# First quarters of x^T and Wv loaded in halves, biases behind them, first four blocks in two passes

**Profile.** One profiled execution on the slowest core, in us unless ns is written; L12 is line 12 of the kernel. 1 busy time (PEld: TensorE's weight loads), 2 busy tenths in 40 slices (PEclk: granted clock), 3 DMA queues, 4 the chain that ended last, 5 costly groups with the idle time before them and its releaser, 6 DMA issues.

```text
span 1828.3 us, 22539 instructions; the slowest of 8 cores (1825.9 to 1828.3 us)
## 1 busy us (share of the span) xinstructions
PE 1798.1 (98%) x8448; PEld 814.5 (45%) x8448; DVE 711.5 (39%) x841; ACT 536.4 (29%) x539; POOL 143.4 (8%) x252
## 2 busy tenths in 40 slices
PE   6999999999999999999999999999999999999997
PEld 2444444444444444434444444444444444444444
DVE  5436777777666666688620000000000030210315
ACT  0135556555555555672211111111110000000001
POOL 3001000000000011010000000000000000000011
PEclk9999999999999999999999999999999999999999
DMA  9934323223253324375876544545544485565776
GB/s 162 161 71 76 61 56 67 55 56 61 59 99 60 53 38 62 57 115 152 230 165 112 81 73 77 79 73 80 75 75 70 75 161 88 95 106 76 156 128 177
DMA packets 70889, 172.45 MB, mean 94 GB/s; under 512 B 22912, under 2 KB 22912, under 8 KB 68480
## 3 DMA queue, kind: packets, MB, share of 16 engines
q0 software_dynamic: 29952, 109.07, 39.4%
q1 hardware_dynamic: 39680, 59.85, 12.6%
q10 hardware_dynamic: 1152, 2.10, 0.5%
HBM read 248.58 MB, written 27.26 MB: 151 GB/s over the span
## 4 chain that ended last, share of the span: by engine, by line
PE 97%; DMA 1%; ACT 1%; DVE 0%; issue 0%; DVEq 0%; POOL 0%; ACTq 0%; POOLq 0%
PE ps L784 24%; PE ps L755 23%; PE ps L469 12%; PE ps L460 12%; PE ps L464 6%; PE ps L607 6%; PE ps L658 6%; PE ps L725 5%; PE ps L744 2%; PE ps L627 1%; PE ps L617 1%; DMA W<-wvc 1%; ACT X L874 0%; PE ps L800 0%; DVE X L1042 0%
## 5 line engine op out<-in xcount | busy, mean ns | idle before, releaser
L755 PE MATMUL ps<-X,W 128*128 128x512 bf16 x1920 | 414.6, 379 | 0.0
L784 PE MATMUL ps<-W,H 128*128 128x512 bf16 x1904 | 412.1, 379 | 0.0
L874 ACT ACTIVATE X<-ps,neg_b 128x1024 bf16<-128x1024 f32 x256 | 284.5, 1112 | 242.1 <-PE ps L658 232.6
L1042 DVE TENSOR_TENSOR X<-X 128x1024 f32<-128x1024 f32 x224 | 274.4, 1225 | 180.1 <-ACT X L874 169.9
L755 PEld LDWEIGHTS ps<-X,W 128*128 128x128 bf16 x1920 | 187.8, 98 | 226.6
L784 PEld LDWEIGHTS ps<-W,H 128*128 128x128 bf16 x1904 | 186.3, 98 | 224.6
L1121 DVE TENSOR_TENSOR X<-ps,bo_bc 128x512 f32<-128x512 f32 x24 | 16.6, 691 | 662.0 <-PE ps L784 660.3
L469 PE MATMUL ps<-W,H 128*128 128x512 bf16 x768 | 188.9, 382 | 15.3 <-DMA W<-wvc 15.3
L917 ACT ACTIVATE H<-ps,b_sb 128x1024 bf16<-128x1024 f32 x64 | 71.3, 1114 | 353.1 <-PE ps L755 347.6
L607 PE MATMUL ps<-X,H 128*128 128x512 bf16 x512 | 152.2, 379 | 2.0 <-ACT X L874 1.7
L658 PE MATMUL ps<-X 128*128 128x512 bf16 x480 | 142.7, 379 | 0.5 <-DVE nprod L986 0.4
(11 more groups left out here) (119 smaller groups left out, 1081.4 us busy)
## 6 DMA issues: line engine op xcount, KB each, us to landing
W<-p1t POOLq DMA_DIRECT2D x62, 512.0 KB, 5.9
W<-p2n POOLq DMA_DIRECT2D x60, 512.0 KB, 8.5
H<-xtc POOLq DMA_DIRECT2D x16, 512.0 KB, 50.7
W<-wqt POOLq DMA_DIRECT2D x16, 512.0 KB, 7.8
xpieces<-xn SPq DMA_DIRECT2D x32, 256.0 KB, 3.9
xbo_scr<-xpieces SPq DMA_DIRECT2D x32, 256.0 KB, 4.3
H<-xbo_scr SPq DMA_DIRECT2D x8, 1024.0 KB, 7.1
x_scr<-H SPq DMA_DIRECT2D x8, 1024.0 KB, 4.9
```

Source lines behind the costliest of these rows:

```text
L755: ins = t.matmul(bank[b0 + c], wslab[ring(ho)][:, half(i, 128)], X[:, i * 1024 + c * 512:i * 1024 + (c + 1) * 512], start=(i == 0), stop=( ...
L784: ins = t.matmul(bank[s], hid[k][:, half(s, 128)], w[:, half(i, 512)], start=(k == 0), stop=(k == (31 if p == 3 and s == 7 else 63)))
L874: a.activation(out=pbuf[n % 3], in_=pair[turn(h, tc) % 2], func=AF.Exp, bias=neg_b[:, h:h + 1]).then_inc(a_exp, 1)
L1042: v.tensor_add(acc, acc, pbuf[n % 3]).then_inc(d_acc, 1)
```

**Timings so far.**

| | before |
|---|---|
| median of 3 runs | 1829.99 us (1829.6 to 1830.45) |
| profiled execution, its own time | 1830.17 us |
| span of its slowest core | 1828.3 us (cores 1825.9 to 1828.3) |
| mean granted TensorE clock | 0.998 to 0.999 on each core |
| TensorE matmul busy | 1798.1 us, 98% of the span, 8448 instructions |
| VectorE / ScalarE / GpSimd busy | 711.5 / 536.4 / 143.4 us |
| chain that ended last | PE 97%, DMA 1%, ACT 1% |

**Reference program.**

```python
q = (x @ Wq.T + bq).reshape(b, s, h, dh)
k = (x @ Wk.T + bk).reshape(b, s, h, dh)
v = (x @ Wv.T + bv).reshape(b, s, h, dh)
q = q * cos(rot); k = k * sin(rot)
scores = einsum('bshd,bthd->bhst', q, k) / sqrt(dh) * spiral_weight[None, :, None, None]
out = einsum('bhst,bthd->bshd', softmax(scores), v).reshape(b, s, d) @ Wo.T + bo
x = layernorm(x + out)
h = gelu(x @ proj1.T + proj1_bias)
x = layernorm(x + h @ proj2.T + proj2_bias)
```

**Modification.** The first x^T chunk and the first Wv chunk are each loaded as two halves (two k-tiles each), in the order x^T half, Wv half, x^T half, Wv half, with four semaphores of their own; the loads behind them keep their order. SyncE issues the first half of `bv` after the second Wv half has landed, and the second half of `bv` after the next x^T chunk (`s_x[4]`) has landed. TensorE takes its first four blocks with k-tiles 0 and 1, then the same four blocks with k-tiles 2 and 3, and goes on with block 4. Since the first chunks no longer count on `s_x[0]` and `s_wv[0]`, the waits on these two are dropped or lowered later on.

```diff
+        s_x0, s_wv0 = [sem("s_x00"), sem("s_x01")], [sem("s_wv00"), sem("s_wv01")]
...
+            e.wait_ge(s_wv0[1], 16)
             load_bv(0)
+            e.wait_ge(s_x[4], 16)
             load_bv(1)
...
             for g in range(4):
-                load(H[:, half(g, 2048)], xtc[g], s_x[g])
-                load(wslab[2 + g], wvc[g], s_wv[g])
+                if g == 0:
+                    for i in range(2):
+                        load(H[:, half(i)], xtc[0][:, half(i)], s_x0[i])
+                        load(wslab[2][:, half(i)], wvc[0][:, half(i)], s_wv0[i])
+                else:
+                    load(H[:, half(g, 2048)], xtc[g], s_x[g])
+                    load(wslab[2 + g], wvc[g], s_wv[g])
                 load(H[:, half(4 + g, 2048)], xtc[4 + g], s_x[4 + g])
                 load(wv1[g], wvc[4 + g], s_wv1[g])
...
+            for n in range(2):
+                t.wait_ge(s_x0[n], 16)
+                t.wait_ge(s_wv0[n], 16)
+                for a in range(4):
+                    for i in range(2 * n, 2 * n + 2):
+                        ins = v_mm(0, a, i, a, 0, 4)
+                    if n == 1:
+                        ins.then_inc(pe_part, 1)
             for g in range(4):
-                for a in range(16):
+                for a in range(4 if g == 0 else 0, 16):
...
                 for i in range(16):
-                    if i % 4 == 0:
+                    if i % 4 == 0 and c >= 2:
                         t.wait_ge(s_x[4 * c + i // 4], 16)
...
-                        t.wait_ge(s_wv[i // 4], 16 * hd)
+                        t.wait_ge(s_wv[i // 4], 16 * hd - (16 if i < 4 else 0))
```

**Effect.** New time over old: 1.0016, so close to no change.

The changed kernel takes 1833.25 us (median of 22 runs; 1832.23 the fastest) against 1830.32 us of the kernel before (22 runs on the same chips): ratio 1.0016, 95% interval 1.0009 to 1.0024. It is slower by 2.9 us, where 3.7 us of gain were forecast, a miss of 6.6 us.

A forecast was written before the change was run, and what follows sets the result against it. TensorE was taken to wait for the first loads until 15.30 us, then run without a gap for 57.48 us. A gain capped at 4.0 us, less 0.3, gave 1830.0 - 3.7 = 1826.3 us, range 1825.2 to 1828.6.

The forecast's parts named there:

- 3.7 us of gain: Whole kernel: at most 4.0 us gained at the start, 0.3 us subtracted for slow matmuls: 1830.0 - 3.7 = 1826.3 us.
- the late bias: Before block 8: first bias, asked for near 12, takes 8.0 us to land; VectorE frees the first bank near 20.5.
- the slow start: First 32 matmuls take 9.13 instead of 7.07 us; part falls into a wait or may return after one; 0.3 us subtracted.
- 512 KB take 3.1 us: First x^T and Wv loads: at about 170 GB/s, 512 KB take 3.1 us.
- the second halves near 12 us: Start of the kernel: second halves of the first x^T and Wv quarters land near 12 us.
- near 9 predicted: Start of the kernel: first halves there 6.2 us sooner, near 9 us, with biases behind and half of each quarter enough.
- The strongest way to slower: Each short wait (block 4, block 8, second quarter) brings back 2.06 us: 6.2 paid against 4 won, 1832.2 us; slower 0.03.
- one for one: TensorE's start: whatever it gains reaches the end in full, provided no later load or eviction becomes the new wait.
- The cap by the second quarters: Second Wv quarter lands near 27.2 us; TensorE comes to it at 31.17, so at most 4.0 us can be gained.

**Why the prediction was wrong.**

**Main cause.** The halves cut each row of a chunk in two, so a half reads 4 KB, leaves out 4 KB, and so on through 1 MB of HBM. Read like that the loads are slow on most cores: 76 to 120 GB/s landed on the slowest core of the changed kernel, where 170 was reckoned. With the same four loads in an otherwise unchanged kernel (one pass, biases early) the time was 1.0020 of the kernel before (1.0010 to 1.0030) and TensorE started at 17.1 to 20.4 us; with the halves laid out without gaps in HBM, and nothing else changed, TensorE started at 15.2 to 15.8 us, as before the change, and the time was 1.0001 (0.9988 to 1.0015). The whole change went from 1.0016 to 1.0000 (0.9990 to 1.0010) when its halves were laid out without gaps. The measured loss of 2.9 us is therefore the price of these gaps. It is less than half of the miss: 3.7 us of gain were forecast, and without gaps there was none. What took those 3.7 us is read from traces below (the late bias and the slow start), not shown by a run that takes it away.

**The step that failed** is "512 KB take 3.1 us", and from it the second halves near 12 us: a rate read from whole chunks was put on loads that read every second 4 KB. The second halves let TensorE go on at 16.3 to 17.0 us on most cores; without gaps they landed at 11.8 us on the slowest core, as predicted. The first halves (near 9 predicted) came at 10.0 to 10.5 us, without gaps at 8.1 to 9.3. The size of the loads is not at fault: cut across the partitions instead, into four loads of 256 KB with whole rows, they cost nothing measurable (1.0002, 0.9992 to 1.0012). Nor is the length of a packet: packets of about 2 KB took 0.22 us without gaps, 0.26 and 0.38 us with gaps in two traces. Of pitch in HBM the Trainium skill (DMA: Bandwidth & Descriptors, "Latency and other measured facts") says that copies slow down at row pitches of 2 MiB and more, and keep their rate at 512 KiB. The runs here show a loss already at a pitch of 8 KB with 4 KB read from each, so the page's rule does not cover this case. Why such a read is slow was not tried. Nor was why some cores got through sooner (second halves at 13.4 us on two cores, 16.9 on the slowest); with the halves alone it was one core of every neighbouring pair, so two neighbours may be in each other's way, which is not shown.

**The late bias, named but under-sized.** The first bias was taken to land 8.0 us after an issue near 12, letting VectorE free the first bank near 20.5. These 8.0 us were the middle of the two early bias loads, which took 5.5 and 10.6 us. On the slowest core it was issued at 16.97 us, because it is tied to the second halves, and took 9.99 us; TensorE waited 3.43 us for the eviction. With late biases alone, and no halves, it took 9.87 us and the kernel 0.9991 of the time before (0.9982 to 1.0000): TensorE started at 11.6 to 13.0 us instead of 15.1 to 15.6, and gave part of that back. The Trainium skill (Trainium Kernel Development and Optimization, "Key Constraints") says that transfers from all issuing queues run on the same 16 engines and interleave; the 256 KB that need 10 us beside a full load queue agree with that, though no run here loaded this bias beside an empty one.

**The slow start, named but charged 0.3 us.** The first 32 matmuls took 9.13 us before, not 7.07, and 0.3 us were subtracted for this cost falling into a wait or coming back after one. The strongest way to slower was that waits bring it back, and they did. On the slowest core of the changed kernel the first 32 matmuls, cut by the wait for the second halves, took 3.57 + 7.43 = 11.00 us (9.74 before on that core), and the 32 behind the wait for the eviction 8.75 instead of 7.07, with a granted clock of 0.52: together 2.9 us. That core's account is: 5.08 us sooner to start, 3.44 and 3.43 us of waits, 2.9 us of slow matmuls, and so some 4.7 us later at the second quarter of the contraction, where 4.9 were measured (36.48 against 31.58 us). Without gaps the wait and the slow matmuls are still there: with the second halves at 11.8 us, the slowest core waited 4.07 us for the eviction, fell to a granted clock of 0.50, took 9.68 us over 31 matmuls and spanned 1829.3 us; a core that waited 1.67 us kept its clock and spanned 1823.5 us. In that execution the three cores with the shortest spans are those that ran the matmuls behind the wait at full speed, and the time is that of the slowest core.

**What held.** A shift of the start reaches the end for the most part, though not one for one as the prediction had it: with the halves alone TensorE started 4.8 us later on the slowest core (20.07 against 15.30) and the kernel was 3.6 us slower, and of the 4.9 us above 3.5 were left in that core's span (1831.6 against 1828.1 us). What lies behind the start of the second quarter took 1795 to 1797 us on all cores of all traces; why it varies was not tried. The cap by the second quarters (4.0 us) never came into play.

**What to carry to other kernels.**

Before a load is split to get its first part sooner, look at what the split does to the read in HBM: parts that leave gaps in the rows moved here at 76 to 120 GB/s in place of about 170 and delayed all that queued behind them; lay the parts out one behind the other. (Cutting across partitions kept the rate too, but there TensorE waited for all parts.) A small load asked for beside a full load queue can be slow (here about 10 us for 256 KB), so whatever frees the first buffer should not be tied to it. And an earlier start followed by a wait is worth less than it looks: the waits of 3.43 and 4.07 us for the eviction were paid twice here, once as idle time and once as matmuls at the lower clock.

**What the runs showed of the hardware.**

The gaps cost by their place in HBM alone: the same four loads, packets of the same size and the same layout in SBUF took TensorE's start from 15.2 to 15.8 us (no gaps) to 17.1 to 20.4 us (gaps of 4 KB). In the traces of the changed kernel with and without gaps, thirteen cores waited 2.70 to 4.27 us for the eviction; on twelve the next 31 or 32 matmuls took 8.36 to 9.73 us, on one (a wait of 3.38 us) 7.07. Ten waits for it of 0.56 to 1.87 us, two of them there and eight with the late biases alone, were all followed by 7.07 us. The granted clock in the windows shown was 0.50 to 0.52 behind waits of 3.43 and 4.07 us, and 1.00 behind one of 1.67 us.
